# Two graph layers on one core: GpSimd's gather program written out, with indices taken from the whole list

## The chip, the cores and the metric

The kernel runs on one core of one Trainium2 chip. The metric is the device time of one launch in microseconds (us); the runs of the kernel before gave 885.59, 886.33 and 894.59 us, with 886.33 as their median. The engines of a core are named as the profile names them: PE is TensorE (PEld its weight loads), DVE is VectorE, ACT is ScalarE, POOL is GpSimd, and SP is the engine that issues the plain transfers. They run side by side and wait for one another through semaphores. POOL does two kinds of work here: small elementwise operations, and the indirect transfers (gathers), for which it writes out the transfer's rows itself and then lets the DMA engines move them.

## The reference, cut to what matters

There are 625 nodes with 256 features and 20,625 directed edges, sorted by destination. Two layers of message passing follow each other, each with a residual and a layer norm:

```python
# layer 0, per edge and then per node
e = relu(edge_attr_256 @ We1 + be1) @ We2 + be2
msg = relu(x[src] + e)
out0 = mlp2((1 + eps) * x + segment_sum(msg, dst), Wn1, bn1, Wn2, bn2)
x = layernorm(x + out0)
# layer 1
ei = concat([x[src], edge_attr_64])
msg = sigmoid(ei @ Wg + bg) * (relu(ei @ W1 + b1) @ W2 + b2)
out1 = layernorm(segment_sum(msg, dst) + x) * gamma + beta
x = layernorm(x + out1)
```

What matters for this change is `x[src]`: in both layers each edge needs a row of a table that is indexed by the edge's source node.

## The kernel before, in words

Edges are taken in 41 blocks of 512, each of four tiles of 128 edges (the last block has two tiles). Layer 0 runs over all blocks, then comes a part per node, then layer 1 runs over all blocks again. Every engine has a program of its own, written by hand, and goes through the blocks in order; the buffers are double (index `q`, the block's parity), so an engine may be about one block ahead of another. `run_steps` (L64) writes a program as five blocks in a row, then a loop with two blocks in its body (L69), then the last blocks in a row.

Layer 0, per block: SP loads the edge features, ACT makes a high part `xh` (L399), POOL the low part `xl` (L327), PE multiplies both (L554, then L570), ACT and DVE handle the hidden layer, DVE adds the gathered rows `xg` (L869), and PE sums the messages by destination through a one-hot matrix (L538). POOL gathers the four tiles of `x[src]` from a table in HBM (L311), 128 rows in each gather.

Layer 1 gathers from another table, `ptab` (625 rows of 512 numbers: the products of `x` with the weights of the core and of the gate). Per block PE does this, in this order: it transposes the gathered rows (L688, which first waits until all four gathers of the block have landed) and adds the edge part (L694), makes the gate's edge part (L709), then the second matrix of the block before (L723), then the sums by destination of the block before that (L538). ACT makes the relu (L494), the next `xh` (L399) and the sigmoid (L486). DVE goes through a fixed order: one-hot (L825), `rf` (L877), adding a window (L846), `rf` (L877), `low` (L885), `hl` (L1000), `low` (L885), `hl` (L1000), two gate sums that read `xg` (L991), and two products (L1011). POOL's step is: gather the block that comes next (`gather`, L301), compute `low` for one tile of an earlier block (`part2_last`, L352, operation on L360), compute `xl` for the next block (`lo`, L323, operation on L327).

`gather(k, b, ...)` waits until the buffer of block b - 2 has been read (`gate_in` from DVE and `h_mm` from PE in layer 1), and until the copy of the indices is there. The wait sits on an operation on one element, `turn` (L309), which stands ahead of the four gathers. The indices of a block are copied by POOL from the whole list `src_all` into `src_slot` (`slots`, L299), one block ahead, after a wait for the gathers of the block before (L317).

Of the kernel before, what the change touches and what calls it, by code (L numbers as in the profile page):

```python
# [26 lines left out]
I32 = mybir.dt.int32  # L27
# [5 lines left out]
P = 128  # L33
# [62 lines left out]
def gnn_two_layers(nc, x, xT, src, dst, dst_first, efT, eaT, We1, be1, We2, be2, Wn1, bn1, Wn2, bn2, eps,  # L96
                   W1, b1, W2, b2, Wg, bg, gamma, beta, out):
    with ExitStack() as ctx:
# [58 lines left out]
        src_all = sb("src_all", [P, TILES], I32)  # L157
        src_slot = sb("src_slot", [P, 2, TPB], I32)
        turn = sb("turn", [1, 1])
        dst_i = sb("dst_i", [P, TILES], I32)  # L160
# [23 lines left out]
        def upper(words):  # L184
# [18 lines left out]
              ("hi_done", "lo_done", "h_mm", "h_evac", "hl_done", "z_mm", "window_mm", "m_done", "relu_done", "rest_done", "mp2_done",  # L203
               "slot_done", "oh_done", "acc_done", "u_mm", "rh_done", "rl_done",
               "gate_in", "gate_done", "mp2_pool", "summed", "all_summed")} for k in range(2)]
# [88 lines left out]
        def _(pool):  # L294
            pool.dma_start(first_i[:, :], dst_first).then_inc(s_idx, 16)
            pool.dma_start(dst_i[:, :], dst).then_inc(s_idx, 16)
            pool.dma_start(src_all[:, :], src).then_inc(s_src, 16)
            def slots(k, b, q):
                nc.gpsimd.tensor_copy(src_slot[:, q, 0:tiles_of(b)], src_all[:, bass.ds(b * TPB, tiles_of(b))]).then_inc(L[k]["slot_done"], 1)  # L299

            def gather(k, b, half, q, table, width):  # L301


                if at_least(b, 2):
                    pool.wait_ge(L[k]["m_done" if k == 0 else "gate_in"], 2 * (b - 1))
                    if k == 1:
                        pool.wait_ge(L[1]["h_mm"], KD * (b - 1))
                pool.wait_ge(L[k]["slot_done"], b + 1)
                nc.gpsimd.tensor_tensor(turn[:, :], iota[0:1, 0:1], iota[0:1, 0:1], ALU.subtract)  # L309
                for t in range(tiles_of(b)):  # L310
                    nc.gpsimd.indirect_dma_start(  # L311
                        xg[:, q, t, 0:width], None, table,
                        bass.IndirectOffsetOnAxis(ap=src_slot[:, q, t:t + 1].bitcast(U32), axis=0),
                    ).then_inc(gathered[k][q], 16)

                if at_least(b, 1):
                    pool.wait_ge(gathered[k][1 - q], 64 * (half + (q == 1)))  # L317
                if not isinstance(b, int) or b + 1 < NBLK:
                    slots(k, b + 1, 1 - q)
                else:  # L320
                    slots(k, 0, 1 - q)

# [7 lines left out]
            def step0(b, half, q):  # L330
                gather(0, b, half, q, xtab, D)
                if not isinstance(b, int) or b + 2 < NBLK:
                    lo(0, b + 2, q, KD)
# [12 lines left out]

            pool.wait_ge(s_src, 16)
            slots(0, 0, 0)
            pool.wait_ge(s_xtab, 16)
            run_steps(pool, step0, NBLK - 1, pairs=PAIRS - 1)  # L350

# [11 lines left out]
            def step1(b, half, q):  # L363
                if not isinstance(b, int) or b + 1 < NBLK:
                    gather(1, b + 1, half + (q == 1), 1 - q, ptab, 2 * D)
                if inside(b - 2):
                    part2_last(b - 2, q)
                if not isinstance(b, int) or b + 1 < NBLK:
                    lo(1, b + 1, 1 - q, 1)


            pool.wait_ge(gathered[0][0], all_gathered(NBLK - 1, (NBLK - 1) // 2))
            pool.wait_ge(L[0]["slot_done"], NBLK + 1)
            slots(1, 0, 0)
            lo(1, 0, 0, 1)
# [6 lines left out]
            pool.wait_ge(s_ptab, 16 * NT)  # L382
            gather(1, 0, 0, 0, ptab, 2 * D)
            run_steps(pool, step1, NBLK + 1, pairs=PAIRS - 1)

# [742 lines left out]
```

## Time and profile before

| What | Value |
|---|---|
| median of three runs | 886.33 us |
| the profiled execution | 885.02 us |
| its span, first to last instruction | 883.2 us |
| PE busy | 835.4 us, 95% of the span |
| POOL busy | 575.9 us, 65% |
| DVE busy | 636.3 us, 72% |
| ACT busy | 422.0 us, 48% |
| gathers of layer 0 (L311), count and mean | 162, 1123 ns |
| gathers of layer 1 (L311), count and mean | 162, 996 ns |

Shares of the whole span mix the two layers, which have different limits. PE's busy share is high in both, because its matmuls are pipelined and their modelled ends overlap. Which engine sets the pace must be read from the chain of waits and from the order of time within one layer. The layer 0 blocks lie between about 20 and 500 us from the span's start, layer 1's between about 552 and 855 us.

### The profile page before, as it was taken

How to read it: one execution, taken by the hardware profiler on the slowest of the kernel's cores; microseconds unless marked ns; L12 is line 12 of the kernel's file. 1: busy time of each engine (PE TensorE's matmuls, PEld its weight loads, DVE VectorE, ACT ScalarE, POOL GpSimd, SP SyncE). 2: the span in 40 equal slices, each digit the busy share in tenths (PEclk: the TensorE clock that was granted, in tenths of full speed). 3: DMA queues.
4: the chain of work that ended last, by engine and by line, in shares of the span. 5: the costliest groups of instructions: out<-in, count | busy, mean ns of one | idle time of the engine just before them, and what ended most of it. 6: DMA issues, size and time to landing. Idle time of an engine off the chain costs nothing.

```text
span 883.2 us, 20495 instructions
## 1 busy us (share of the span) xinstructions
PE 835.4 (95%) x7118; PEld 765.4 (87%) x7118; DVE 636.3 (72%) x1082; ACT 422.0 (48%) x651; POOL 575.9 (65%) x625
## 2 busy tenths in 40 slices
PE   7899999999999999999999989699999999999991
PEld 5799999999999999999999977699999899899980
DVE  5597666776666766666776644398888888888884
ACT  4475566665566665565655431133333333333321
POOL 3687666766666766667666201788888888888830
PEclk9999999999999999999999999899999999999996
DMA  4843233322233222233221102566666666566610
GB/s 156 271 137 95 71 95 95 95 83 78 76 95 95 89 83 68 93 95 95 85 74 57 47 4 71 160 182 181 191 181 184 173 179 184 166 185 184 180 42 31
DMA packets 45705, 103.92 MB, mean 118 GB/s; under 512 B 7981, under 2 KB 13593, under 8 KB 45674
## 3 DMA queue, kind: packets, MB, share of 16 engines
q0 software_dynamic: 20864, 63.89, 25.0%
q1 hardware_dynamic: 24378, 39.62, 14.4%
q8 instruction: 18, 0.29, 0.1%
q14 instruction: 13, 0.11, 0.0%
q10 hardware_dynamic: 432, 0.00, 0.0%
HBM read 100.93 MB, written 2.56 MB: 117 GB/s over the span
## 4 chain that ended last, share of the span: by engine, by line
PE 61%; POOL 17%; issue 9%; DMA 8%; DVE 2%; POOLq 1%; SPq 0%; ACT 0%; ACTq 0%; DVEq 0%
PE bank L570 26%; PE bank L554 25%; POOL xg L311 12%; DMA xg<-ptab,src_slot 6%; PE bank L538 4%; POOL xl L327 3%; DMA be2b<-in_be 1%; PE bank L589 1%; POOL low L360 1%; PE bank L626 1%; PE bank L655 1%; PE bank L723 1%; DMA ptab<-mf_gate 1%; POOL src_slot L299 1%; POOL turn L309 0%
## 5 line engine op out<-in xcount | busy, mean ns | idle before, releaser
L327 POOL TENSOR_TENSOR xl<-raw,xh 128x1024 fp32r<-128x1024 f32 (+2 forms) x81 | 146.7, 1811 | 125.5 <-ACT xh L399 125.5
L311 POOL DMA_INDIRECT xg<-xtab,src_slot x162 | 181.8, 1123 | 43.3 <-issue 43.2
L311 POOL DMA_INDIRECT xg<-ptab,src_slot x162 | 161.4, 996 | 44.2 <-issue 42.8
L570 PE MATMUL bank<-we_l,hh 128*128 128x256 f32 x648 | 183.4, 283 | 0.0
L570 PE MATMUL bank<-we_h,hh 128*128 128x256 f32 x648 | 183.2, 283 | 0.0
L570 PE MATMUL bank<-we_h,hl 128*128 128x256 f32 x648 | 183.2, 283 | 0.0
L860 DVE TENSOR_TENSOR hl<-hf,hh 128x512 fp32r<-128x512 f32 (+1 forms) x164 | 114.7, 702 | 72.4 <-ACT hf L424 72.1
L885 DVE TENSOR_TENSOR low<-rf 128x512 bf16<-128x512 f32 (+1 forms) x162 | 150.1, 927 | 0.1
L494 ACT ACTIVATE hh<-bank 128x512 fp32r<-128x512 f32 (+1 forms) x82 | 48.7, 594 | 200.1 <-PE bank L694 200.1
L554 PE MATMUL bank<-xh,we_h 128*128 128x512 f32 (+1 forms) x328 | 131.9, 402 | 8.3 <-issue 6.9
L421 ACT ACTIVATE hh<-bank,be1c 128x512 fp32r<-128x512 f32 (+1 forms) x164 | 112.3, 685 | 44.4 <-PE bank L554 34.8
L877 DVE TENSOR_TENSOR rf<-mf_gate 128x512 f32<-128x512 f32 x162 | 110.9, 686 | 28.6 <-ACT mf_gate L430 28.6
L554 PE MATMUL bank<-xh,we_l 128*128 128x512 f32 (+1 forms) x328 | 127.9, 390 | 0.0
L554 PE MATMUL bank<-xl,we_h 128*128 128x512 f32 (+1 forms) x328 | 127.3, 388 | 0.0
L570 PEld LDWEIGHTS bank<-we_l,hh 128*128 128x128 f32 x648 | 124.2, 192 | 1.5
L570 PEld LDWEIGHTS bank<-we_h,hh 128*128 128x128 f32 x648 | 124.2, 192 | 1.5
L570 PEld LDWEIGHTS bank<-we_h,hl 128*128 128x128 f32 x648 | 124.2, 192 | 0.0
L430 ACT ACTIVATE mf_gate<-mf_gate 128x512 f32<-128x512 f32 x81 | 51.2, 632 | 146.6 <-DVE mf_gate L869 146.6
L424 ACT ACTIVATE hf<-bank,be1c 128x512 f32<-128x512 f32 (+1 forms) x164 | 111.2, 678 | 7.5 <-DVE hl L860 7.5
L869 DVE TENSOR_TENSOR mf_gate<-bank,xg 128x512 f32<-128x512 f32 x81 | 56.0, 692 | 50.9 <-PE bank L570 50.4
L723 PE MATMUL bank<-w_h,hh 128*128 128x256 f32 x324 | 91.7, 283 | 0.0
L723 PE MATMUL bank<-w_l,hh 128*128 128x256 f32 x324 | 91.6, 283 | 0.0
(122 smaller groups left out, 1832.1 us busy)
## 6 DMA issues: line engine op xcount, KB each, us to landing
raw<-in_efT SPq DMA_DIRECT2D x40, 512.0 KB, 3.8
raw<-in_eaT SPq DMA_DIRECT2D x80, 128.0 KB
xg<-xtab,src_slot POOLq DMA_INDIRECT x162, 3.0
xg<-ptab,src_slot POOLq DMA_INDIRECT x162
ptab<-mf_gate SPq DMA_DIRECT2D x5, 250.0 KB
wn<-in_Wn SPq DMA_DIRECT2D x2, 512.0 KB
xn<-in_x SPq DMA_DIRECT2D x1, 625.0 KB
xtab<-yn SPq DMA_DIRECT2D x1, 625.0 KB
```

Source lines behind the costliest of these rows:

```text
L311: nc.gpsimd.indirect_dma_start(xg[:, q, t, 0:width], None, table, bass.IndirectOffsetOnAxis(ap=src_slot[:, q, t:t + 1].bitcast(U32), axis= ...
L327: nc.gpsimd.tensor_tensor(xl[:, q, 0:n, 0:e], raw[:, q, 0:n, 0:e], xh[:, q, 0:n, 0:e].bitcast(F32), ALU.subtract).then_inc(L[k]["lo_done"], 1)
L421: nc.scalar.activation(hh[:, q, m, 0:e], bank[m][:, 0:e], ACT.Relu, bias=be1c[:, m:m + 1])
L424: nc.scalar.activation(hf[:, m % 2, 0:e], bank[m][:, 0:e], ACT.Relu, bias=be1c[:, m:m + 1]).then_inc(L[0]["h_evac"], 1)
L430: nc.scalar.activation(mf[:, q, tiles, :], mf[:, q, tiles, :], ACT.Relu).then_inc(L[0]["relu_done"], 1)
L554: mm = nc.tensor.matmul(bank[m][:, 0:e], we1[w][:, k, m * P:(m + 1) * P], v[:, q, k, 0:e], start=(n == 0), stop=(n == len(passes) - 1))
L570: mm = nc.tensor.matmul(bank[4 + c][:, (t % 2) * D:(t % 2 + 1) * D], v[:, q, k, t * P:(t + 1) * P], we2[w][:, k, :], start=(n == 0), stop= ...
L723: mm = nc.tensor.matmul(bank[4 + c][:, (t % 2) * D:(t % 2 + 1) * D], lhs, rhs, start=(n == 0), stop=(n == len(passes) - 1))
L860: nc.vector.tensor_tensor(hl[:, q, m, 0:e], hf[:, m % 2, 0:e], hh[:, q, m, 0:e].bitcast(F32), ALU.subtract).then_inc(L[0]["hl_done"], 1)
L869: nc.vector.tensor_tensor(mf[:, q, 2 * c:2 * c + 2, :], bank[4 + c][:, :].rearrange("p (t d) -> p t d", t=2), xg[:, q, 2 * c:2 * c + 2, 0: ...
L877: nc.vector.tensor_tensor(rf[:, q, tiles, :], m, upper(m), ALU.subtract).then_inc(L[k]["rest_done"], 1)
L885: nc.vector.tensor_tensor(low[:, q, tiles, :], rf[:, q, tiles, :], upper(rf[:, q, tiles, :]), ALU.subtract).then_inc(L[k]["mp2_done"], 1)
```

## The change

POOL's two loops over the blocks are replaced by Python loops that write every block out, so that POOL's program has no branch, no register and no loop counter. A gather now takes its column of indices from `src_all` itself, at an offset that is a constant in each instruction. The copies into `src_slot`, the operation `turn`, and the wait for the gathers of the block before are gone. The waits that `turn` carried (`m_done` in layer 0, `gate_in` and `h_mm` in layer 1) now sit on the first gather of each block. No other engine's program is changed; line numbers behind the edit move up by some fifteen.

```diff
-            def slots(k, b, q):
-                nc.gpsimd.tensor_copy(src_slot[:, q, 0:tiles_of(b)], src_all[:, bass.ds(b * TPB, tiles_of(b))]).then_inc(L[k]["slot_done"], 1)
-
-            def gather(k, b, half, q, table, width):
-
-
-                if at_least(b, 2):
+            def gather(k, b, table, width):
+
+                q = b % 2
+                if b >= 2:
                     pool.wait_ge(L[k]["m_done" if k == 0 else "gate_in"], 2 * (b - 1))
                     if k == 1:
                         pool.wait_ge(L[1]["h_mm"], KD * (b - 1))
-                pool.wait_ge(L[k]["slot_done"], b + 1)
-                nc.gpsimd.tensor_tensor(turn[:, :], iota[0:1, 0:1], iota[0:1, 0:1], ALU.subtract)
                 for t in range(tiles_of(b)):
                     nc.gpsimd.indirect_dma_start(
                         xg[:, q, t, 0:width], None, table,
-                        bass.IndirectOffsetOnAxis(ap=src_slot[:, q, t:t + 1].bitcast(U32), axis=0),
+                        bass.IndirectOffsetOnAxis(ap=src_all[:, b * TPB + t:b * TPB + t + 1].bitcast(U32), axis=0),
                     ).then_inc(gathered[k][q], 16)
-
-                if at_least(b, 1):
-                    pool.wait_ge(gathered[k][1 - q], 64 * (half + (q == 1)))
-                if not isinstance(b, int) or b + 1 < NBLK:
-                    slots(k, b + 1, 1 - q)
-                else:
-                    slots(k, 0, 1 - q)
...
-            run_steps(pool, step0, NBLK - 1, pairs=PAIRS - 1)
+            for b in range(NBLK):
+                step0(b, b // 2, b % 2)
...
-            gather(1, 0, 0, 0, ptab, 2 * D)
-            run_steps(pool, step1, NBLK + 1, pairs=PAIRS - 1)
+            gather(1, 0, ptab, 2 * D)
+            for b in range(NBLK + 2):
+                step1(b, b // 2, b % 2)
```

The first place to see it is POOL in the middle of layer 1. Before, the body of the loop for its first block; the rows without a tile are the sequencer's (registers and waits), and the bracket names the semaphores that a row waits for:

```order
L308 REGISTER_ALU [waits h_mm_l1,gate_in_l1]
L309 TENSOR_TENSOR turn<-iota 1x1 [waits slot_done_l1]
L311 DMA xg<-ptab,src_slot 128x512 x4
L317 ISA
L299 ISA [waits gathered_l1_1]
L299 COPY src_slot<-src_all 128x4
L354 ISA
L356 REGISTER_ALU [waits rest_done_l1]
L360 TENSOR_TENSOR low<-rf 128x256 [waits summed_l1]
L327 TENSOR_TENSOR xl<-raw,xh 128x512 [waits hi_done_l1]
```

Now, a block there, with the new line numbers (the gather is L304, `low` L346, `xl` L313):

```order
L304 DMA xg<-ptab,src_all 128x512 [waits h_mm_l1,gate_in_l1]
L304 DMA xg<-ptab,src_all 128x512 x3
L346 TENSOR_TENSOR low<-rf 128x256 [waits summed_l1,rest_done_l1]
L313 TENSOR_TENSOR xl<-raw,xh 128x512 [waits hi_done_l1]
```

Of ten rows four are left: four gathers, `low`, `xl`. The first gather now stands directly behind the `xl` of the step before and carries the wait itself.

The second place is POOL at the start of layer 1, behind the node part (`xn`). Before:

```order
L380 TENSOR_TENSOR xn<-x,beta_b 125x1280 [waits s_nodew,x1_done,m_done_l0]
L309 TENSOR_TENSOR turn<-iota 1x1 [waits slot_done_l1,s_ptab]
L311 DMA xg<-ptab,src_slot 128x512 x4
L299 COPY src_slot<-src_all 128x4
L309 TENSOR_TENSOR turn<-iota 1x1 [waits slot_done_l1]
L311 DMA xg<-ptab,src_slot 128x512 x4
L299 COPY src_slot<-src_all 128x4 [waits gathered_l1_0]
L327 TENSOR_TENSOR xl<-raw,xh 128x512 [waits hi_done_l1]
```

Now:

```order
L364 TENSOR_TENSOR xn<-x,beta_b 125x1280 [waits s_nodew,x1_done,m_done_l0]
L304 DMA xg<-ptab,src_all 128x512 [waits s_ptab]
L304 DMA xg<-ptab,src_all 128x512 x7
L313 TENSOR_TENSOR xl<-raw,xh 128x512 [waits hi_done_l1]
```

The first eight gathers of layer 1 now stand in one row, and the wait for the first of them to land is gone from between.

## Rows read from the trace of the kernel before

**Rows 1.** The page: POOL's busy tenths in 40 slices of the span.

```profile
POOL 3687666766666766667666201788888888888830
```

**Rows 2.** The page: the chain that ended last, by engine.

```profile
PE 61%; POOL 17%; issue 9%; DMA 8%; DVE 2%; POOLq 1%; SPq 0%; ACT 0%; ACTq 0%; DVEq 0%
```

**Rows 3.** The chain in order of time, one layer 0 block: start, us, what.

```profile
240.83 5.75 PE bank L554 x24
...
253.04 5.55 PE bank L554 x24
```

**Rows 4.** Waits of POOL from 20 to 500 us: us in total, times, longest.

```profile
POOL xl L327 <- ACT xh L399: 107.0, 37, 3.4
```

**Rows 5.** Waits of POOL, then of PE, from 579 to 842 us (layer 1).

```profile
POOL xg L311 <- issue: 38.2, 140, 1.4
POOL xg L311 <- DVE rf L877: 1.2, 4, 0.3
...
PE bank L688 <- DMA xg<-ptab,src_slot: 6.8, 18, 1.1
```

**Rows 6.** Timeline of POOL, one layer 1 block: start, us, operation, idle before.

```profile
601.05 0.18 POOL L309 TENSOR_TENSOR turn<-iota 1x1 f32<-1x1 f32 x1
601.39 1.00 POOL L311 DMA_INDIRECT xg<-ptab,src_slot  x1 [0.15 <-issue]
602.69 0.94 POOL L311 DMA_INDIRECT xg<-ptab,src_slot  x1 [0.30 <-issue]
603.94 0.95 POOL L311 DMA_INDIRECT xg<-ptab,src_slot  x1 [0.30 <-issue]
605.19 0.94 POOL L311 DMA_INDIRECT xg<-ptab,src_slot  x1 [0.30 <-issue]
606.13 0.20 POOL L299 COPY src_slot<-src_all 128x4 int32 x1
606.28 0.62 POOL L360 TENSOR_TENSOR low<-rf 128x256 bf16<-128x256 f32 x1
606.86 1.30 POOL L327 TENSOR_TENSOR xl<-raw,xh 128x512 fp32r<-128x512 f32 x1
608.11 0.18 POOL L309 TENSOR_TENSOR turn<-iota 1x1 f32<-1x1 f32 x1
```

**Rows 7.** Timeline of PE, the same block: first transposes, last two sums, next block's transposes.

```profile
601.95 0.65 PE L688 MATMUL bank<-ident,xg 128*128 128x128 f32 x4 [0.33 <-DMA xg<-ptab,src_slot]
...
608.76 0.19 PE L538 MATMUL bank<-onehot,rf 128*128 128x64 bf16 x1
608.79 0.19 PE L538 MATMUL bank<-onehot,low 128*128 128x64 bf16 x1
609.01 0.43 PE L688 MATMUL bank<-ident,xg 128*128 128x128 f32 x2
```

**Rows 8.** Timeline of PE: first transposes of the third and the fortieth block of layer 1.

```profile
573.42 0.44 PE L688 MATMUL bank<-ident,xg 128*128 128x128 f32 x2 [0.43 <-DMA xg<-ptab,src_slot]
...
841.47 0.44 PE L688 MATMUL bank<-ident,xg 128*128 128x128 f32 x2 [0.33 <-DMA xg<-ptab,src_slot]
```

**Rows 9.** Timeline of POOL: a `turn` that took longer, and the gather behind it.

```profile
761.30 0.38 POOL L309 TENSOR_TENSOR turn<-iota 1x1 f32<-1x1 f32 x1
761.82 1.27 POOL L311 DMA_INDIRECT xg<-ptab,src_slot  x1 [0.15 <-issue]
```

**Rows 10.** Timelines of POOL and DVE: a long gather, and what DVE did meanwhile.

```profile
688.88 1.40 POOL L311 DMA_INDIRECT xg<-ptab,src_slot  x1 [0.30 <-issue]
...
688.78 0.68 DVE L877 TENSOR_TENSOR rf<-mf_gate 128x512 f32<-128x512 f32 x1
```

**Rows 11.** The gathers of layer 1: shortest, median and longest in ns; the page's group.

```profile
L311 POOL DMA_INDIRECT xg<-ptab,src_slot x162: 942/957/1437, 551.7 to 842.2; - x162
...
L311 POOL DMA_INDIRECT xg<-ptab,src_slot x162 | 161.4, 996 | 44.2 <-issue 42.8
```

**Rows 12.** Timeline of DVE: the two gate sums that free a gather buffer.

```profile
605.48 1.27 DVE L991 TENSOR_TENSOR mf_gate<-bank,xg 128x512 f32<-128x512 f32 x2
```

More of the change, by code:

```diff
@@ L157, in gnn_two_layers @@
         src_all = sb("src_all", [P, TILES], I32)
-        src_slot = sb("src_slot", [P, 2, TPB], I32)
-        turn = sb("turn", [1, 1])
         dst_i = sb("dst_i", [P, TILES], I32)
@@ L203, in gnn_two_layers @@
               ("hi_done", "lo_done", "h_mm", "h_evac", "hl_done", "z_mm", "window_mm", "m_done", "relu_done", "rest_done", "mp2_done",
-               "slot_done", "oh_done", "acc_done", "u_mm", "rh_done", "rl_done",
+               "oh_done", "acc_done", "u_mm", "rh_done", "rl_done",
                "gate_in", "gate_done", "mp2_pool", "summed", "all_summed")} for k in range(2)]
@@ L330, in step0 @@
             def step0(b, half, q):
-                gather(0, b, half, q, xtab, D)
+                gather(0, b, xtab, D)
                 if not isinstance(b, int) or b + 2 < NBLK:
@@ L347, in _ @@
             pool.wait_ge(s_src, 16)
-            slots(0, 0, 0)
             pool.wait_ge(s_xtab, 16)
-            run_steps(pool, step0, NBLK - 1, pairs=PAIRS - 1)
+            for b in range(NBLK):
+                step0(b, b // 2, b % 2)
             def part2_last(b, q):
@@ L364, in step1 @@
                 if not isinstance(b, int) or b + 1 < NBLK:
-                    gather(1, b + 1, half + (q == 1), 1 - q, ptab, 2 * D)
+                    gather(1, b + 1, ptab, 2 * D)
                 if inside(b - 2):
@@ L372, in _ @@
             pool.wait_ge(gathered[0][0], all_gathered(NBLK - 1, (NBLK - 1) // 2))
-            pool.wait_ge(L[0]["slot_done"], NBLK + 1)
-            slots(1, 0, 0)
             lo(1, 0, 0, 1)
```

## The prediction, on record before the changed kernel ran

> **What bounds the kernel now.** I first read the page's slices and chain, to see whether one engine holds the whole program back or different ones in different stages. POOL's share of time is about 6 tenths in the first half and 8 in the second [rows 1]; the chain that ended last is PE for 61%, but POOL has 17% of it and DMA 8% [rows 2]. So I took the layers apart, with the chain in order of time and the waits of each.
>
> In layer 0 the chain is PE's matmuls, block after block, about 12.2 us each (240.83 to 253.04) [rows 3]. POOL there waits for ACT's `xh` 37 times, 107.0 us in total, about 2.9 us a block [rows 4]. POOL is early, so what it saves becomes more waiting.
>
> In layer 1 the chain runs through POOL. Between 579 and 842 us POOL waits for another engine for 1.2 us in all; the other pauses, 38.2 us in 140 pieces, are its own issue time in front of gathers [rows 5]. PE, in contrast, waits for the gathered rows 18 times. Those 6.8 us understate it, since the ends of matmuls are modelled, so I take PE's own work from starts: from the first transposes at 601.95 to the start of the last sum at 608.79, plus the 0.03 us at which sums follow each other (608.76, 608.79), is 6.87 us; the next block's transposes start at 609.01 [rows 7]. Between the third and the fortieth block lie 37 periods in 841.47 - 573.42 = 268.05 us, or 7.245 us each [rows 8]. An undisturbed cycle of POOL is 608.11 - 601.05 = 7.06 us [rows 6]. So: PE's own work 6.87, POOL's own cycle 7.06, the real period 7.245. What is left, 0.185 us a block, is gathers that take longer than usual: their median is 957 ns, but their mean 996 and the longest 1437 [rows 11].
>
> Where that comes from is shown by one of them: the gather at 688.88 takes 1.40 us instead of 0.95, while DVE's `rf`, an operation with two SBUF inputs, runs from 688.78 to 689.46 [rows 10]. The excess of 0.45 is about what DVE still had to do once the gather had begun. I call this a collision.
>
> **The change, part by part.** The price of each edit is read from one block of POOL [rows 6].
>
> The copy: it starts at 606.13 and `low` behind it at 606.28. Without it `low` starts as the last gather ends: 0.15 us a block.
>
> The operation `turn`: it starts at 608.11, 1.25 us behind the start of `xl` (606.86), and the first gather comes 0.34 behind it (601.05 to 601.39), so 1.59 from `xl` to gather. Now the gather follows `xl`, which no row shows. `xl` lasts 1.30. With no pause at all, or the small overlap with which elementwise operations follow each other, the gather starts 1.25 to 1.30 behind `xl`, and 0.29 to 0.34 is saved. With the 0.30 that stands between two gathers it starts at 1.60, and nothing is saved (0.01 is lost). I take the 0.15 that stands between `turn` and a gather, since this is the only pause between an elementwise operation and a gather in the trace, and since it stays 0.15 where `turn` took 0.38 [rows 9], so it counts from the end of the operation, not from its start. The gather then starts at 1.45: 0.14 us saved.
>
> The loop: the block I read lies inside POOL's loop, and there is no pause in it but those named, so branches and register steps lie in the shade of the gathers: nothing gained. If the longer program were late at the sequencer, gathers of at most 1.4 us and their pauses are the cover. The wait for the last gathers: POOL never waits for a gather in this stretch [rows 5], so nothing. Moving the waits for `gate_in` and `h_mm` from `turn` to the gather: behind the waiting gather stand `low` and `xl`, for which PE waits. But the buffer's last reader, DVE's gate sum, ends at 606.75 [rows 12] and `turn` comes at 608.11 [rows 6]: POOL can run 1.36 us earlier against DVE before this wait holds it. No cost.
>
> So POOL's own cycle goes from 7.06 to 7.06 - 0.15 - 0.14 = 6.77 us, which is under PE's 6.87. If the collisions stay as they are, 0.185 a block, POOL needs 6.955, still over PE by a little. That is the forecast for the period: 37 x 0.29 = 10.7 us. The two sets of gathers ahead of these periods lose the same, 2 x 0.29 = 0.6. Behind the fortieth block nothing is gained. Layer 0 gives nothing, covered by the 2.9 us that POOL waits there; without them it would give up to 0.29 a block. Sum: 11.3 us.
>
> The rule that speaks against the collisions, and so for more gain than this, is in the Trainium skill, "SBUF — State Buffer", section "Who interferes with whom": a VectorE instruction with two SBUF inputs contends with a GpSimd instruction that reads SBUF, not with one that only writes it, and the page infers that a tensor_tensor leaves descriptor generation alone. By it the gathers would never be stretched and the kernel would come to the time of rival 1. The trace differs: 1.40 us for a gather beside a two-input `rf` [rows 10], so I keep the collisions in the sum.
>
> The profiled execution took 885.02 us, so the sum gives 873.7. The median of the runs, 886.33, is 1.3 above the profiled one, which would give 875.0. I forecast **874.5 us**.
>
> **The rivals.**
>
> Rival 1, PE becomes the bound. POOL may now run ahead by up to 1.36 us, and 0.10 us of collisions a block fit under PE's 6.87. If POOL settles where few gathers meet DVE's two-input operations, the period is 6.87: 37 x 0.375 + 0.6 = 14.5 us, about 871.5. For it speaks that quiet blocks like the one read are common; against it that the collisions depend on where POOL stands against DVE, and that this moves.
>
> Rival 2, much of the gain is eaten. Two ways lead there. If the pause in front of the first gather is 0.30, `turn` saved nothing, the cycle is 6.91, and with 0.185 the period is 7.095: 37 x 0.15 + 0.6 = 6.2 us, about 880. If the earlier POOL meets DVE in a worse place, so that each block pays one collision of 0.45, the period is 7.22: 37 x 0.025 + 0.6 = 1.5 us, about 884.5. For it speaks that VectorE's five operations with two SBUF inputs follow each other closely and four gathers 1.25 us apart must step through them; 0.29 us of shift is about half the length of one. From 0.26 us of collisions a block the gain is under 1%.
>
> Rival 3, slower. The train of four gathers falls so that two of them meet DVE's two-input operations in each block: 0.90 us, a period of 7.67, which is 37 x 0.425 - 0.6 = 15.1 us more, about 901. It decides from 0.73 us a block on (period 7.50) that the kernel is over 1% slower. Against it: the longest gather of all is 0.48 over the median [rows 11], and a late POOL makes PE and DVE late too, so that the meeting place moves on.
>
> That the change does not do what it says I can exclude, since POOL's order of instructions shows copies, `turn` and branches gone.
>
> **How the numbers follow.** Chances: forecast 0.40, rival 1 0.22, rival 2 0.32, rival 3 0.06. A difference of 1%, 8.9 us, is about what a measurement of this kernel can tell from no change; it lies at 877.5 us. The forecast's mechanism with collisions between 0.10 and 0.26 a block lies under it for the most part, and so does rival 1: faster 0.57. Rival 2 and the rest of the forecast: within 1% 0.37. Rival 3: slower 0.06. The range goes from PE's floor with a little for the run (870) to 883, which takes in both bounds of the pause (without any, POOL's cycle is 6.57 to 6.62 and PE's floor holds) and most of rival 2.
>
> **What would show it.** Spacing of `xl` and the first gather: 1.45 (forecast), 1.30 or less, or 1.60. From gather to `low`: no pause. First transposes of the third and the fortieth block: 37 periods of 6.95, of 6.87 (rival 1), of 7.1 to 7.2 (rival 2), of over 7.5 (rival 3). The mean of layer 1's gathers: about 996 ns if collisions stay; near 960 if they go; over 1050 if they grow. POOL waiting for DVE's gate sum ahead of its gathers would show that it is early and PE the bound. Layer 0's blocks should keep their 12.2 us, and the wait for `xh` should grow by about 0.3 a block. Longer waits of PE for gathers that POOL issued earlier than now would show slower landings, a cost that I left out. The prediction is wrong if POOL's own cycle does not shrink by about 0.29, or if collisions lie outside 0.10 to 0.26 us a block.

## The result, and the profile after

The changed kernel takes 883.38 us (median of 20 runs, 879.55 to 885.36), the kernel before 886.00 in 20 runs beside it: a ratio of 0.9969, with an interval of 0.9956 to 0.9983. So it is faster, by some 2.7 us (by the ratio, 0.3%) instead of the 11.5 that were forecast. The profiled execution took 883.08 us against 885.02, a difference of 1.94 us, and its span is 881.3 us.

Begin with POOL's own work, in the timeline of the changed kernel (start, us, operation, idle before), one block of layer 1 as in [rows 6]:

```profile
653.41 0.96 POOL L304 DMA_INDIRECT xg<-ptab,src_all  x1 [0.16 <-issue]
654.67 0.95 POOL L304 DMA_INDIRECT xg<-ptab,src_all  x1 [0.30 <-issue]
655.92 1.10 POOL L304 DMA_INDIRECT xg<-ptab,src_all  x1 [0.30 <-issue]
657.34 0.95 POOL L304 DMA_INDIRECT xg<-ptab,src_all  x1 [0.31 <-issue]
658.29 0.64 POOL L346 TENSOR_TENSOR low<-rf 128x256 bf16<-128x256 f32 x1
658.86 1.32 POOL L313 TENSOR_TENSOR xl<-raw,xh 128x512 fp32r<-128x512 f32 x1
660.34 0.96 POOL L304 DMA_INDIRECT xg<-ptab,src_all  x1 [0.16 <-issue]
```

`low` starts as the last gather ends (657.34 + 0.95 = 658.29), and from `xl` to the next gather it is 660.34 - 658.86 = 1.48, with a pause of 0.16. The cycle is 660.34 - 653.41 = 6.93, and one gather in it took 1.10 instead of 0.95; without that 0.15 it would be 6.78. The copy's 0.15 and the 0.14 of `turn` are both gone from POOL's cycle, as forecast.

The blocks did not follow. The timeline of PE in the changed kernel, first transposes of the third and the fortieth block, answering to [rows 8]:

```profile
577.00 0.55 PE L673 MATMUL bank<-ident,xg 128*128 128x128 f32 x3 [0.81 <-DMA xg<-ptab,src_all]
...
838.71 0.55 PE L673 MATMUL bank<-ident,xg 128*128 128x128 f32 x3
```

These 37 periods take 261.71 us, 7.073 each, instead of 268.05 and 7.245. That is 6.34 us won. But the third block starts 577.00 - 573.42 = 3.58 us later, and from the fortieth block to the end of the span it is 42.6 us instead of 41.7. 6.34 - 3.58 - 0.82 = 1.94, the difference of the two profiled executions. So two things are to be explained: why 0.29 us less of POOL's work in a block shortened the block by only 0.17, and where the start lost its 3.58.

The page of the changed kernel, the chain by engine and the two groups of gathers:

```profile
PE 63%; POOL 19%; issue 11%; DMA 3%; DVE 2%; SPq 0%; ACT 0%; ACTq 0%; POOLq 0%; DVEq 0%
...
L304 POOL DMA_INDIRECT xg<-xtab,src_all x162 | 178.4, 1101 | 63.7 <-issue 39.9
L304 POOL DMA_INDIRECT xg<-ptab,src_all x162 | 165.1, 1019 | 54.5 <-issue 44.1
```

Against [rows 2] the landings of transfers have mostly left the chain (8% to 3%), while POOL (17 to 19%) and its issue time (9 to 11%) have grown in it: POOL still sets the pace of layer 1 (e4 and e6 below bear this out). And the mean gather of layer 1 went up, from the 996 ns of [rows 11] to 1019. Of 162 gathers 46 take over 1.05 us (before: 22), and 12 over 1.2 us (before: 8). One of these, in the timelines of POOL and of DVE of the changed kernel, answers to [rows 10]:

```profile
640.33 1.39 POOL L304 DMA_INDIRECT xg<-ptab,src_all  x1 [0.30 <-issue]
642.02 1.08 POOL L304 DMA_INDIRECT xg<-ptab,src_all  x1 [0.30 <-issue]
...
640.20 0.68 DVE L862 TENSOR_TENSOR rf<-mf_gate 128x512 f32<-128x512 f32 x1
640.80 0.28 DVE L831 TENSOR_TENSOR acc<-acc,bank 128x128 f32 x1
641.00 0.68 DVE L862 TENSOR_TENSOR rf<-mf_gate 128x512 f32<-128x512 f32 x1
```

The long gather ends at 641.72, just behind the end of the second `rf` (641.68). That is how the long ones end throughout: of the 12 over 1.2 us, 11 end 0.02 to 0.03 us behind an `rf`, and one 0.22 behind a `low`. In the kernel before, five of the 8 end 0.22 behind a `low` instead: the place where gathers and DVE meet has moved.

The waits of the changed kernel (us in total, times, longest), POOL from 20 to 500 us, then POOL and PE from 579 to 842, answering to [rows 4] and [rows 5]:

```profile
POOL xl L313 <- ACT xh L384: 152.5, 38, 4.8
...
POOL xg L304 <- issue: 40.6, 147, 1.5
...
PE bank L673 <- DMA xg<-ptab,src_all: 5.2, 11, 1.2
```

In layer 0 what POOL saves becomes waiting for `xh`, as forecast: 4.0 us a block instead of 2.9. In layer 1 POOL waits for nearly nothing but its own issue.

### The profile page after: what moved, and what is told of

It is laid out like the page before. It is cut to its first block, busy times and chain, and to the rows that moved or that the text cites. A ratio compares the mean times of both kernels' runs of the same rounds, so it can differ in the third digit from the quotient of the medians.

```text
span 881.3 us, 19951 instructions
## 1 busy us (share of the span) xinstructions
PE 835.2 (95%) x7118; PEld 760.3 (86%) x7118; DVE 637.5 (72%) x1082; ACT 421.9 (48%) x651; POOL 523.2 (59%) x459
## 4 chain that ended last, share of the span: by engine, by line
PE 63%; POOL 19%; issue 11%; DMA 3%; DVE 2%; SPq 0%; ACT 0%; ACTq 0%; POOLq 0%; DVEq 0%
PE bank L539 26%; PE bank L555 26%; POOL xg L304 15%; PE bank L523 4%; POOL low L346 2%; POOL xl L313 2%; PE bank L708 1%; DMA be2b<-in_be 1%; DMA xg<-ptab,src_all 1%; PE bank L574 1%; PE bank L640 1%; PE bank L611 1%; DMA ptab<-mf_gate 1%; PE bank L673 1%; PE bank L679 1%
## 5 line engine op out<-in xcount | busy, mean ns | idle before, releaser
L313 POOL TENSOR_TENSOR xl<-raw,xh 128x1024 fp32r<-128x1024 f32 (+2 forms) x81 | 147.5, 1821 | 174.4 <-ACT xh L384 174.4
L304 POOL DMA_INDIRECT xg<-xtab,src_all x162 | 178.4, 1101 | 63.7 <-issue 39.9
L304 POOL DMA_INDIRECT xg<-ptab,src_all x162 | 165.1, 1019 | 54.5 <-issue 44.1
L555 PE MATMUL bank<-we_l,hh 128*128 128x256 f32 x648 | 181.0, 279 | 0.0
L555 PE MATMUL bank<-we_h,hl 128*128 128x256 f32 x648 | 180.9, 279 | 0.0
L539 PE MATMUL bank<-xh,we_h 128*128 128x512 f32 (+1 forms) x328 | 134.4, 410 | 8.5 <-issue 6.4
L539 PE MATMUL bank<-xl,we_h 128*128 128x512 f32 (+1 forms) x328 | 130.3, 397 | 0.0
L539 PE MATMUL bank<-xh,we_l 128*128 128x512 f32 (+1 forms) x328 | 130.1, 397 | 0.0
L555 PEld LDWEIGHTS bank<-we_h,hh 128*128 128x128 f32 x648 | 121.6, 188 | 1.8
L555 PEld LDWEIGHTS bank<-we_l,hh 128*128 128x128 f32 x648 | 121.5, 188 | 1.8
L555 PEld LDWEIGHTS bank<-we_h,hl 128*128 128x128 f32 x648 | 121.5, 188 | 0.0
```

The source lines that it names most:

```text
L304: nc.gpsimd.indirect_dma_start(xg[:, q, t, 0:width], None, table, bass.IndirectOffsetOnAxis(ap=src_all[:, b * TPB + t:b * TPB + t + 1].bit ...
L313: nc.gpsimd.tensor_tensor(xl[:, q, 0:n, 0:e], raw[:, q, 0:n, 0:e], xh[:, q, 0:n, 0:e].bitcast(F32), ALU.subtract).then_inc(L[k]["lo_done"], 1)
L539: mm = nc.tensor.matmul(bank[m][:, 0:e], we1[w][:, k, m * P:(m + 1) * P], v[:, q, k, 0:e], start=(n == 0), stop=(n == len(passes) - 1))
L555: mm = nc.tensor.matmul(bank[4 + c][:, (t % 2) * D:(t % 2 + 1) * D], v[:, q, k, t * P:(t + 1) * P], we2[w][:, k, :], start=(n == 0), stop= ...
```

## The experiments

Each kernel ran beside the kernel before on one chip, and its ratio is against that; the medians of different rows can come from different chips. Four readings of each trace are put side by side: a block of layer 0 (from the first one-hot sum of its third to that of its thirty-ninth block, over 36), the write of the first gate rows into `ptab` (its piece of the chain), the first transposes of layer 1's third block, and layer 1's period (from there to the fortieth, over 37), with the number of layer 1's gathers over 1.05 us.

| kernel | median, us | ratio, 95% interval | layer 0 block | `ptab` write | third block | period | over 1.05 |
|---|---|---|---|---|---|---|---|
| before (profile shown) | 886.00 | | 12.039 | 5.50 | 573.42 | 7.244 | 22 |
| changed (profile shown) | 883.38 | 0.9969 [0.9956, 0.9983] | 12.060 | 6.39 | 577.00 | 7.073 | 46 |
| e1: loops written out alone | 885.42 | 0.9993 [0.9967, 1.0019] | 12.039 | 5.21 | 574.67 | 7.225 | 24 |
| e2: new form in layer 0 alone | 885.41 | 1.0008 [0.9983, 1.0034] | 12.044 | 5.32 | 572.11 | 7.198 | 23 |
| e3: new form in layer 1 alone | 881.64 | 0.9949 [0.9920, 0.9978] | 12.041 | 4.99 | 573.73 | 7.124 | 56 |
| e4: changed, `low` all on DVE | 875.85 | 0.9893 [0.9855, 0.9931] | 12.057 | 6.34 | 573.43 | 6.926 | 58 |
| e5: before, `low` all on DVE | 881.22 | 0.9957 [0.9940, 0.9973] | 12.045 | 5.12 | 571.59 | 7.159 | 64 |
| e6: changed, `rf` from PSUM | 876.23 | 0.9893 [0.9871, 0.9915] | 12.060 | 6.35 | 576.84 | 6.928 | 19 |
| e7: changed, again | 883.74 | 0.9979 [0.9964, 0.9994] | 12.058 | 6.95 | 576.76 | 7.124 | 54 |
| e8: before, again | 885.14 | 0.9993 [0.9976, 1.0010] | 12.039 | 5.06 | 573.12 | 7.214 | 25 |
| e9: changed, tensors kept | 881.74 | 0.9932 [0.9902, 0.9962] | 12.040 | 5.19 | 574.79 | 7.199 | 62 |
| e10: e9 and `low` all on DVE | 875.32 | 0.9871 [0.9841, 0.9902] | 12.036 | 5.01 | 572.84 | 6.979 | 52 |
| e11: before, tensors moved | 888.81 | 1.0020 [0.9997, 1.0043] | 12.059 | 6.29 | 576.08 | 7.392 | 40 |
| e12: e9 with `turn` back | 882.62 | 0.9950 [0.9928, 0.9972] | 12.042 | 4.93 | 573.05 | 7.186 | 45 |
| e13: changed, 192 bytes in | 885.76, one run | | 12.130 | 6.49 | 578.10 | 7.112 | 60 |
| e14: 64 bytes ahead of `mf_gate` | 885.29, one run | | 12.055 | 5.01 | 575.17 | 7.176 | 65 |

### Which part of the change acts (e1, e2, e3)

The loops alone, in the kernel before:

```diff
-            run_steps(pool, step0, NBLK - 1, pairs=PAIRS - 1)
+            for b in range(NBLK):
+                step0(b, b // 2, b % 2)
...
-            run_steps(pool, step1, NBLK + 1, pairs=PAIRS - 1)
+            for b in range(NBLK + 2):
+                step1(b, b // 2, b % 2)
```

> POOL's two loops written out, with copies of the indices, `turn` and the wait for the last gather kept as before. Theory (branches, registers and the longer program cost nothing, because they lie in the shade of the gathers): within 1.5 us of the kernel before, layer 1's mean period 7.2 to 7.3 us. Rival (the loop itself cost time, or a longer program has to be fetched late): 3 us or more to either side, with pauses of POOL in front of instructions that were not there before.

It measures 885.42, no difference. The new form in layer 0 alone (layer 1 keeps loop, copies and `turn`):

```diff
...
-                    gather(0, b, half, q, xtab, D)
+                    gather0(0, b, xtab, D)
...
```

> The change made in layer 0 alone; layer 1 keeps loop, copies and `turn`. Theory (layer 0 is PE's, nothing is gained there, and the later start of layer 1 in the changed kernel's profile is the granted clock of that execution, not the change): within 1 us of the kernel before. Rival (the change costs time in layer 0): 2 to 3.5 us slower than before, with layer 0's last matmul 2 to 3 us later also in this profile and layer 0 periods up by 0.03 us.

885.41, no difference either. And in layer 1 alone:

```diff
...
-                    gather(1, b + 1, half + (q == 1), 1 - q, ptab, 2 * D)
+                    gather1(1, b + 1, ptab, 2 * D)
...
```

> The change made in layer 1 alone; layer 0 keeps loop, copies and `turn`. Theory (all of the gain is layer 1's, 37 periods of about 7.07 in place of 7.245): 4 to 7 us faster than before, and a second gather of about 1.4 us in about every second block. Rival (layer 1 gains nothing by itself): within 1 us of before.

881.64, faster by 0.22 to 0.8%. So the gain comes from layer 1's block; neither the branches nor layer 0 show any. The number of stretched gathers goes up here as well (56).

### What eats POOL's shorter cycle (e4, e5, e6, e12)

If POOL's own length were what counts, taking more work from it would go on paying. Here DVE does the last quarter of `low` too, in the changed kernel:

```diff
-                if inside(b - 2):
-                    part2_last(b - 2, q)
...
-                if k == 1:
-                    pe.wait_ge(S["mp2_pool"], b + 1)
...
-                if k == 1 and c == pairs_of(b) - 1:
-                    tiles = slice(2 * c, 2 * c + 1)
```

> The changed kernel with POOL's `low` of layer 1 (0.6 us a block) given back to DVE, whose last `low` of a block grows from 256 to 512 columns. POOL's own cycle falls to about 6.2 us, so that up to 0.65 us of collisions a block fit under PE's 6.85. Theory (POOL's cycle plus collisions sets the period of the changed kernel, PE is next at 6.82 to 6.95): period 6.88, about 7 us faster than the changed kernel, about 876. Rival (something else than POOL holds layer 1 at 7.07, such as the landing of the gathers or DVE): no gain, or slower, as DVE has 0.27 us more to do in each block.

875.85, and a period of 6.926. Its gathers are stretched as often (58), but little hangs on that any more. The waits of e4 between 590 and 820 us:

```profile
POOL xg L304 <- issue: 31.8, 101, 1.5
POOL xg L304 <- DVE mf_gate L970: 17.3, 32, 0.9
...
PE bank L669 <- DMA xg<-ptab,src_all: 1.5, 2, 1.1
```

In 32 blocks POOL now waits, 0.54 us on average, for DVE's gate sum: it is early, and PE almost never waits for gathers. This is the bound that rival 1 described, reached by a shorter POOL and not by fewer collisions. The same edit of `low` on the kernel before:

> The kernel before (loop, copies, `turn`) with POOL's `low` of layer 1 given to DVE, as in the run with the changed kernel. POOL's own cycle falls from 7.06 to about 6.49 us, which is under PE's own 6.85 with 0.36 us of collisions a block to spare. Theory (the change acts through the length of POOL's cycle alone, and only as long as POOL is the bound): period 6.88 to 6.95, the time of the changed kernel with the same edit, 875 to 878. Rival (the copies, `turn` and the loop cost time in another way too): 4 us or more slower than that.

881.22: not the theory's 875 to 878, but what the rival said. The period falls only from 7.244 to 7.159, though POOL has lost some 0.57 us of `low` a block. The waits of POOL in e5 between 590 and 820 us:

```profile
POOL turn L309 <- DVE mf_gate L985: 3.8, 12, 0.8
```

Two things eat most of the 0.57. The mean gather rises from 996 to 1041 ns, which is 0.18 us for the four of a block. And in 12 of some 32 blocks POOL, now early, waits at `turn` for DVE's gate sum, some 0.3 us, after which the first gather starts 0.46 us behind `turn` instead of 0.15. With the tensors in the same place (e9 and e10, described below) the new form of the gathers is worth 7.159 - 6.979 = 0.18 us a block where `low` is on DVE (e5 to e10), and 7.244 - 7.15 = 0.09 where POOL keeps it (before to e9, without one long wait of e9). In time both edits together are worth 1.07% (e4, 0.69 to 1.45), alone 0.31% and 0.43%; these intervals leave open whether together is more than the sum.

Next, the stretching itself. The `rf` of layer 1 takes its second operand from PSUM instead of SBUF, so that the results of e6 are not those of the reference; PE waits for `rf` before it uses that bank again, later than before:

```diff
-                    pe.wait_ge(L[1]["m_done"], 2 * (b - 1) + c + 1)
+                    pe.wait_ge(L[1]["rest_done"], 2 * (b - 1) + c + 1)
...
-                nc.vector.tensor_tensor(rf[:, q, tiles, :], m, upper(m), ALU.subtract).then_inc(L[k]["rest_done"], 1)
+                if k == 1:
+                    sub = bank[4 + c][:, :].rearrange("p (t d) -> p t d", t=2)
+                else:
+                    sub = upper(m)
+                nc.vector.tensor_tensor(rf[:, q, tiles, :], m, sub, ALU.subtract).then_inc(L[k]["rest_done"], 1)
```

> The changed kernel, with DVE's two `rf` operations of a layer 1 block reading their second operand from PSUM in place of SBUF (the same sizes; the numbers of layer 1 are then not those of the reference). PE's wait for the bank moves from the products to `rf`. Theory (a gather is stretched while DVE runs an operation with two SBUF inputs): no second gather of 1.4 us is left, the mean of layer 1's gathers falls from 1019 to under 990 ns, the period to about 6.9, about 6 us faster than the changed kernel. Rival (the stretch belongs to the gathers themselves, to their tables or their rows, whatever DVE does): gathers of 1.4 us stay, period 7.05 to 7.15.

POOL's instructions are those of the changed kernel. The group of e6's layer 1 gathers:

```profile
L304 POOL DMA_INDIRECT xg<-ptab,src_all x162 | 158.3, 977 | 55.1 <-issue 43.7 <-DMA ptab<-mf_gate 9.7 <-DVE mf_gate L980 1.4
```

The mean falls from 1019 to 977 ns, one gather of 162 is over 1.2 us, the period is 6.928, and the time 876.23. `rf` itself takes as long as before (679 ns by the mean, 688 in the changed kernel), so it is not a shorter DVE that helps. With `rf`'s second SBUF input out of the way the changed kernel comes within 2 us of its forecast. This shows that the input costs most of the missing gain. It does not show what share DVE's other operations have, since `low` still has two SBUF inputs in e6 and the blocks fall differently.

Last, the reverse: `turn` comes back in front of each block's gathers, with the waits (e9, described below, is the kernel to compare with, since it has the same tensors):

```diff
...
+                nc.gpsimd.tensor_tensor(turns[:, k * NBLK + b:k * NBLK + b + 1], iota[0:1, 0:1], iota[0:1, 0:1], ALU.subtract)
```

> The changed kernel with both tensors kept, and with a small operation of POOL back in front of each block's gathers that carries the waits, as `turn` did (each block writes a column of its own). POOL's own cycle is .14 us longer than without it. Theory, that the period is set by where gathers meet DVE's operation of two SBUF inputs more than by the length of POOL's cycle: within 2 us of the run with tensors kept alone. Rival, that what POOL's cycle loses is added in full: 38 x .14 = 5.3 us slower than that run.

882.62, 0.88 us over e9's 881.74 on the same chip, not 5.3. POOL's own cycle is longer, as its timeline in e12 shows (from `xl` at 642.44 to the gather at 644.03 it is 1.59, as before the change):

```profile
642.44 1.31 POOL L317 TENSOR_TENSOR xl<-raw,xh 128x512 fp32r<-128x512 f32 x1
643.70 0.18 POOL L306 TENSOR_TENSOR turns<-iota 1x1 f32<-1x1 f32 x1
644.03 0.97 POOL L308 DMA_INDIRECT xg<-ptab,src_all  x1 [0.15 <-issue]
```

but the block is not: 7.186 against 7.199 (e9's period holds one block of 8.74 us, the fourth, where POOL waits once 2.36 us for DVE; without its excess it is about 7.15). So most of what POOL saved by dropping `turn` it lost in longer gathers, 62 of over 1.05 us against 45. The size is rough, since two traces of the changed kernel itself differ by 0.05 us a block (7.073 and 7.124).

### Where the start was lost (e7, e8, e9, e11, e13, e14)

First, whether it was chance. Both kernels unchanged, again:

> The changed kernel once more, for a second trace on the chip of these runs. Theory (the start of layer 1 at 577.0 us in its first trace, 3.6 later than before, is the granted clock of that execution): third block's transposes between 572 and 575, time 880 to 883. Rival (the change makes the start later): again 576 to 578.

> The kernel before, measured against itself and traced once more. Theory: ratio 1 within its interval; period of layer 1 7.15 to 7.3, since how often the gathers collide differs between executions; third block's transposes 572 to 575. Rival (executions are alike to 0.3%): period 7.24 within 0.02.

The changed kernel's third block comes at 576.76 again, the kernel before's at 573.12, so the late start is not mere chance; but e4, with the changed kernel's tensors, has 573.43, so a part of it is. That part is the granted clock near the start. Here is the chain's piece of PE's first 24 matmuls in the second block of layer 0 (start, us, what), in the kernel before, in the changed kernel, and in e8, which is the kernel before again:

```profile
35.11 5.69 PE bank L554 x24
...
35.57 7.39 PE bank L539 x24
...
34.97 7.36 PE bank L554 x24
```

Between 34 and 42 us the mean granted clock was 1.00 of the full 2.4 GHz in the first of these traces and 0.79 in the other two, which spent a part of the stretch at the lower level, 1.2 GHz. Just ahead, PE had paused for 2.65, 1.85 and 2.66 us, so the pause does not tell them apart. All 16 traces split by this clock: in the five at 1.00 (before, e2, e4, e5, e13) the first one-hot sum of layer 0 starts at 46.24 to 46.94 us, in the eleven others at 47.59 to 48.45. Both kernels and both places of the tensors are on either side, so this difference belongs to the execution and not to the change.

What is left follows the kernel. Two columns of the table show it: blocks of layer 0, and the write of the gate rows. PE's timelines, first sums of the third and thirty-ninth block of layer 0, in the kernel before:

```profile
70.42 0.20 PE L538 MATMUL bank<-onehot,mf_gate 128*128 128x64 bf16 x1
...
503.83 0.20 PE L538 MATMUL bank<-onehot,mf_gate 128*128 128x64 bf16 x1
```

and in the changed kernel:

```profile
72.56 0.20 PE L523 MATMUL bank<-onehot,mf_gate 128*128 128x64 bf16 x1
...
506.71 0.20 PE L523 MATMUL bank<-onehot,mf_gate 128*128 128x64 bf16 x1
```

433.41 us against 434.15: 12.039 and 12.060 us a block, the same in the repeats to 0.002, all at a granted clock of 1.00. PE's program was not touched. But the diff also deletes the declarations of `src_slot` and `turn`, and all SBUF tensors declared behind them move down by 64 bytes in each partition. So both are declared again, in their old place, and used by nothing:

```diff
+        src_slot = sb("src_slot", [P, 2, TPB], I32)
+        turn = sb("turn", [1, 1])
```

> The changed kernel with the two tensors that it no longer uses, src_slot and turn, still allocated at their old places, so that all later tensors lie where they lay before; nothing touches them. Theory, that the late start comes from where tensors lie: blocks of layer 0 take 12.04 us each instead of 12.06, the write of the first gate rows lands in 5.0 to 5.5 us instead of 6.4 to 6.9, the first transposes of the third block of layer 1 come at 572 to 575 us instead of 576.8 to 577.0, and the time is about 2 us under the changed kernel's, 881. Rival, that the new program of POOL itself or the clock makes the start late: 12.06, 6.3 to 7 and 576 to 578, and 883 to 884.

And in the kernel before they are declared behind all others, so that the others move while no instruction changes:

> The kernel before, with src_slot and turn allocated behind all other tensors instead of ahead of them, so that the others lie where they lie in the changed kernel; instructions are those of before. Theory of the places: blocks of layer 0 of 12.06 us, the write of the first gate rows 6.3 to 7 us, third block's transposes at 575.5 to 577.5, and about 2 us slower than before. Rival: 12.04, 5.0 to 5.5, 572 to 574.5, no difference from before.

The pieces of the chain that hold the write (start, us, what), in the kernel before:

```profile
545.84 5.50 DMA ptab<-mf_gate
```

in the changed kernel:

```profile
548.80 6.39 DMA ptab<-mf_gate
```

in e9, with the tensors back:

```profile
547.95 5.19 DMA ptab<-mf_gate
```

and in e11, the kernel before with the tensors moved:

```profile
548.24 6.29 DMA ptab<-mf_gate
```

Both times the write and the layer 0 block (12.040 and 12.059) go with the place of the tensors and not with POOL's program. In e11 the third block comes at 576.08. (The profiled execution of e11 was its slowest, 893.65 us, and the long period of 7.392 is that execution's.) In time, e9 has 0.9932 where the changed kernel had 0.9969 and 0.9979, and e11 is 1.8 us over the kernel before, at 1.0020; the size agrees with the 2 us expected, but e9's interval overlaps those of the changed kernel, and e11's reaches to 0.9997, so that the times alone would not show it.

What about the place counts? In the kernel before these tensors happen to start on multiples of 128 bytes. With 192 unused bytes instead of 64 they do so again, 128 bytes further on:

```diff
+        pad = sb("pad", [P, 48])
```

> The changed kernel with an unused tensor of 192 bytes a partition in the place of src_slot and turn (64 bytes). All later tensors then start 192 bytes further on than in the changed kernel, 128 further than in the kernel before, so again on multiples of 128 bytes. Theory, that the start on multiples of 128 counts: blocks of layer 0 of 12.04 us, first gate rows written in 5.0 to 5.5 us. Rival, that the particular addresses of the kernel before count, or the distance from other tensors: 12.05 or more, or 6 us or more.

The theory does not hold: the write takes 6.49 us, and the layer 0 block is the slowest of all, 12.130 us. Then 64 bytes just ahead of `mf_gate`, so that it, `rf`, `low` and the one-hot lie as before and the operands of the edge matmuls do not:

```diff
+        pad = sb("pad", [P, 16])
         mf_gate = sb("mf_gate", [P, 2, 2, TPB, D])
```

> The changed kernel with 64 unused bytes a partition just ahead of mf_gate. Then mf_gate, rf, low and the one-hot start on multiples of 128 bytes as in the kernel before, while the operands of the edge matmuls (raw, xh, xl, hh, hl, hf) and xg lie 64 off as in the changed kernel. Theory, that each transfer and matmul pays for its own operand: the write of the first gate rows, which reads mf_gate, lands in 5.0 to 5.5 us, while blocks of layer 0 stay at 12.06 us. Rival, that one of the two follows the other: both as in the changed kernel (6.3 to 7 us and 12.06), or both as before.

The write lands in 5.01 us, and the layer 0 block stays at 12.055. So the write of the gate rows pays for the place of what is declared from `mf_gate` on, the layer 0 block mostly for the place of the tensors ahead of it. Which property of an address makes the difference stays open.

### The better version (e10)

e4's edit on top of e9:

> The changed kernel with both tensors kept as above, and with the last piece of `low` moved from POOL to DVE, as in the earlier run of that edit (875.85). Theory of the places of the tensors: the same start as in the run above, and about 2 us under that earlier run, 873 to 875. Rival: no difference from it, 875 to 877.

875.32 us, 0.9871 [0.9841, 0.9902]: faster than the kernel before by 1.0 to 1.6%, and than the changed kernel. Beside e4 (0.9893) the intervals overlap, so that e10 is not shown to be better than e4, and the 2 us expected of the tensors are not there in the times. Its write takes 5.01 us instead of 6.34, but its period is 6.979 instead of 6.926, which over 37 blocks is 2.0 us the other way. The chain's pieces for the second matrix of layer 1, one block in e4 and one in e10, show where:

```profile
576.45 3.30 PE bank L704 x28
...
575.83 3.36 PE bank L706 x28
```

The same 28 matmuls take 3.36 us with the tensors in their old place and 3.30 with them 64 bytes down, in e11 too, where POOL's program is that of before. So the deleted declarations cost layer 0 and the write something and give PE some 0.06 us a block in layer 1.

## Why the prediction was wrong, step by step

**What stood.** In layer 1 POOL set the pace, and layer 0 gave nothing (e2). The copy was worth its 0.15; the pause behind `xl` is 0.16, where 0.15 was taken and 0.30 was the other end; there is no pause from gather to `low`. POOL's own cycle came out at 6.78 in the block shown, 6.77 by the forecast. The loop was worth nothing (e1). PE's own work, 6.87 by the prediction, is borne out by e4, whose quiet blocks alternate between 6.82 and 6.94. Moving the waits to the gather cost nothing in the middle of layer 1.

**The step that failed** in the sum is the sentence "if the collisions stay as they are, 0.185 a block". They are 7.073 - 6.77 = 0.30 us a block, 0.35 in the repeat (7.124), and about 0.38 in e9 with the tensors in their old place, outside the 0.10 to 0.26 that the prediction itself named as its condition. The gathers account for most of it: four times their mean over their old median is 4 x (1019 - 957) = 0.25 us, where it was 4 x (996 - 957) = 0.16, so that 0.09 of the 0.12 that came on top are longer gathers. Rival 2's second way is what came: an earlier POOL meets DVE in a worse place. Its size was between: it priced a period of 7.22, 0.45 a block. In the sum the term is 37 x (7.073 - 6.955) = 4.4 us of the forecast's 11.3. That it is caused in the main by `rf`'s second SBUF input, and not by something else in POOL's new program, is shown by e6, where the same program of POOL has a period of 6.93. The forecast kept a size that was read from the trace of before. But the number of collisions depends on POOL's place against DVE, and the change moves just that: in e12 most of the 0.14 us that `turn` adds to POOL's cycle is given back by fewer collisions, and the long gathers of the changed kernel end behind `rf`, no longer behind `low`.

The changed kernel's periods from its eighteenth block on alternate: 7.44, 6.97, 7.35, 6.96, 7.51, 6.96 us. My reading, which no run tests, is that a block with a stretched gather lands late and delays DVE, that the next block's gathers then fall into a free place, and that POOL so catches up and meets `rf` again.

**The term that was missing** is the start, 3.58 us, with the 0.6 that were booked for the first two sets of gathers. "Layer 0 gives nothing" was right for POOL's work, and the wait for `xh` covered it, but the forecast had no term for where tensors lie. Of the 3.58, 36 x 0.021 = 0.74 us are layer 0's blocks and 6.39 - 5.50 = 0.89 the write of the gate rows, both shown by e9 and e11 to come from the deleted declarations. Another 48.45 - 46.39 = 2.06 are there already at the first sum of layer 0. They are no term of the change: 7.39 - 5.69 = 1.70 of them are the piece at the lower granted clock, which the first trace of the kernel before happened not to have and its second, e8, had (47.93). The three are 0.11 more than the 3.58, in stretches not followed up.

**The tail**, 0.82 us, was not forecast. The kernel before alone has 41.7 us in its first trace and 43.2 in e8, so this is no more than executions differ by. Together 4.4 + 0.6 + 3.58 + 0.82 = 9.4 us are missing of the 11.3, and 1.94 are left.

**How a collision looks** was read wrongly in a detail. The prediction took the excess of the gather at 688.88 for what `rf` still had to do. But `rf` ended at 689.46 there, and the gather at 690.28: 0.22 us behind the end of the `low` that DVE ran next (689.38 to 690.06). So an operation of two inputs that follows can hold the gather as well, and the excess is set by a train of them and not by what is left of the first.

**Layer 0's wait** for `xh` grew by 1.1 us a block, where 0.3 was said. The price of `turn` and of the copy was taken from layer 1. In layer 0 of the kernel before they took longer, as its groups from 20 to 500 us show (busy us, mean ns):

```profile
L309 POOL TENSOR_TENSOR turn<-iota 1x1 f32<-1x1 f32 x41 | 25.7, 626 | 18.5 <-DMA xtab<-yn 12.3 <-DVE mf_gate L869 6.2
L299 POOL COPY src_slot<-src_all 128x4 int32 (+2 forms) x41 | 17.2, 420 | 0.2
```

0.63 + 0.42 is about the 1.1. It cost nothing, being covered.

**What the gathers contend with.** The Trainium skill, "SBUF — State Buffer", section "Who interferes with whom", infers that a tensor_tensor leaves descriptor generation alone; by it the gain would have been larger than forecast. This case decides against it: 46 of 162 gathers over 1.05 us, and with `rf`'s second input moved from SBUF to PSUM 19 of 162 and a mean of 977 instead of 1019 ns. Keeping collisions in the sum was right; holding them constant was not.

**The range** ended at 883.0, below the 884.5 of rival 2's second way, which is the one that came. The time, 883.38, lies just above it. That it came near the 884.5 is luck: that way had 1.5 us to win in all, where the periods alone won 6.34, and the start and the tail, which it did not have, took 4.4 of them back.

## What to carry to other kernels

Contention is no constant of a kernel: where an engine is stretched by another's work, a shorter program moves it against the other, so price a saving with the contention both as it stands and at one meeting per block, and ask which of the two the new phase makes likely. A saving on such an engine can be eaten until the engine is early enough to wait for something else, as in e4 and e10, where POOL has 0.57 us less to do and stretched gathers no longer set the pace; but there the next bound, PE, ends the gain. And a deleted tensor is an edit by itself: it moves all that are declared behind it, which here cost one stage and helped another, so compare with a version that keeps the space, and look at the granted clock of both traces, before reading a difference of 2 us as the program's.

## What was not expected of the hardware

- A gather of 128 rows that is stretched beside DVE's operations of two SBUF inputs ends with them: in e10 16 of the 17 gathers over 1.2 us take 1.42 to 1.44 us, and end 0.22 to 0.23 us behind a `low`; in the changed kernel 11 of 12 end 0.02 to 0.03 us behind an `rf`.
- The place of tensors in SBUF changed times. With `mf_gate` in its old place the write of the gate rows took 4.93 to 5.50 us (ten traces), 64 bytes further down 6.29 to 6.95 (five). A block of layer 0 went from 12.04 to 12.06, and the second matrix of a layer 1 block from 3.36 to 3.30, the other way. 128 bytes above the old place the write took 6.49 us and the layer 0 block 12.13 (one trace).
- POOL pauses once ahead of the 276th gather of the launch, the second of layer 1's twenty-ninth block, for 1.18 to 2.18 us in all 16 traces, with POOL's loop (1.38 in the kernel before) or without it (1.52 in the changed kernel). It is the same gather whatever the program around it; why is not explained:

```profile
754.72 1.00 POOL L304 DMA_INDIRECT xg<-ptab,src_all  x1 [1.52 <-issue]
```
